# A layer with global attention and a ternary-weight FFN on 8 cores: query rows three pairs ahead in four buffers, the FFN's split visits over seven pairs

### Which function is being tuned?

```python
def layer(x, Wq, Wk, Wv, Wr, w_gate, w_up, w_down):   # x: 16 x 2048 x 1024, float32
    xn = layernorm(x)
    # attention with one global query and one global key for each sequence, SCALE = 1/32
    query, key, value = xn @ Wq, xn @ Wk, xn @ Wv
    alpha = softmax(query * SCALE, axis=-1)
    gq = sum(query * alpha, axis=1)
    p = gq[:, None, :] * key
    beta = softmax(p * SCALE, axis=-1)
    gk = sum(p * beta, axis=1)
    attn = query + (gk[:, None, :] * value) @ Wr
    # FFN, inner width 4096; weights rounded to -1, 0, 1 by their mean absolute value,
    # rows rounded to integers by the row's largest absolute value
    gate = silu(bitlinear(xn, w_gate)); up = bitlinear(xn, w_up)
    ffn = bitlinear(gate * up, w_down)
    return x + attn + ffn
```

### Which lines change?

- The query rows: `xnf` and `xn16` get four buffers each, and a pair's statistics, normalising and largest values are made one step earlier (statistics and normalising of pair r + 3, row maximum and rounding of pair r + 2, in step r). TensorE turns tile i + 4 after the product of tile i, in place of tile i + 2 ahead of it. The order of SyncE's stores and loads follows.
- The sums of the gate weights are spread over steps -1 to 11, those of the up weights over 12 to 23 (before: -1 to 14 and 15 to 25). The totals and means follow earlier, the first 16 quads start a step earlier, and the last of them are spaced otherwise. ScalarE in place of SyncE issues the loads of Wv and Wr.
- NA is 7: 14 units are spilled, and the 16 late quads are made in units 0 to 13 instead of 0 to 9.
- ScalarE takes the sums of the down weights as three single pieces between a unit's other work, in place of two together at its end. The loads of down quads are issued ahead of the store of the one before, and GpSimd rounds down quads at the end of a unit.

```diff
-NA = 5
+NA = 7
-QUAD_STEP = [16, 17, 18, 19, 20, 21, 22, 23, 27, 28, 28, 29, 29, 30, 31, 31]
-QUAD_UNIT = {16: 0, 17: 0, 18: 1, 19: 1, 20: 2, 21: 2, 22: 3, 23: 4, 24: 4, 25: 5, 26: 6, 27: 6, 28: 7, 29: 8, 30: 8,
-             31: 9}
+QUAD_STEP = [15, 16, 17, 18, 19, 20, 21, 22, 26, 27, 27, 28, 29, 29, 30, 31]
+QUAD_UNIT = dict(zip(range(16, 32), (0, 1, 2, 2, 3, 4, 5, 6, 6, 7, 8, 9, 10, 11, 12, 13)))
-GSUM = {r: 2 for r in range(-1, 15)}
-USUM = {r: 3 for r in range(15, 26)}
-USUM[25] = 2
+GSUM = {r: 3 if r % 2 else 2 for r in range(-1, 12)}
+GSUM[11] = 2
+USUM = {r: 2 if r < 16 else 3 for r in range(12, 24)}
...
-    xnf = ring("xnf", 2, D, F32, 116.0)
-    xn16 = ring("xn16", 2, D, BF16, 124.0)
+    xnf = ring("xnf", 2, D, F32, 116.0) + ring("xnf2", 2, D, F32, 62.0)
+    xn16 = ring("xn16", 2, D, BF16, 124.0) + ring("xn162", 2, D, BF16, 70.0)
...
             # ScalarE, query stage
-            for r in range(-2, 16):
+            for r in range(-3, 16):
+                if r + 3 < NP:
+                    odd_stat(r + 3)
+                for k in range(2):
...
+                    if r >= 0:
+                        if r == 8 and k == 1:
+                            evac(0)
+                        expo(2 * r + k)
+                        if r + 2 < NP:
+                            keep_xnT(2 * r + 4 + k)
+                    if k == 0 and r + 3 < NP:
+                        ln_exp(r + 3)
...
             # ScalarE, gate and up units
                 silu(si11, ad11, u, G11, 2 * p)
+                dsum_turn(u, 0)
...
-                if 12 <= u < 28:
-                    dsum_piece(2 * (u - 12))
-                    dsum_piece(2 * (u - 12) + 1)
...
             # VectorE, query stage
-            for r in range(-2, 16):
+            for r in range(-3, 16):
+                if r + 3 < NP:
+                    even_stat(r + 3)
                 if r >= 0:
                     soft_max(2 * r)
-                if r + 2 < NP:
-                    even_stat(r + 2)
+                if 0 <= r + 2 < NP:
+                    row_max(r + 2)
                 if r >= 0:
                     soft_weight(2 * r)
-                if 0 <= r + 1 < NP:
-                    row_max(r + 1)
                 if r >= 0:
                     soft_max(2 * r + 1)
-                if r + 2 < NP:
-                    neg_bias(r + 2)
+                if r + 3 < NP:
+                    neg_bias(r + 3)
...
             # GpSimd, query stage
-                    at(g, xi_done, t - 1)
-                    xnf_done.up(g.tensor_scalar(xnf[k], xbuf[t % 6], rstd(r)[:, k:k + 1], nb(r)[:, k:k + 1],
+                    at(g, xi_done, t - 3)
+                    xnf_done.up(g.tensor_scalar(xnf[t % 4], xbuf[t % 6], rstd(r)[:, k:k + 1], nb(r)[:, k:k + 1],
                                                 ALU.mult, ALU.add))
...
-            for r in range(-2, 16):
-                if 0 <= r + 1 < NP:
-                    rounded(r + 1)
-                if r + 2 < NP:
-                    normal(r + 2)
+            for r in range(-3, 16):
+                if r + 3 < NP:
+                    normal(r + 3)
+                if 0 <= r + 2 < NP:
+                    rounded(r + 2)
...
             # TensorE, query stage
             for i in range(64):
                 t = i % NT
-                if i + 2 < NT:
-                    turn(i + 2)
...
                 qk_done.up(last)
+                if i + 4 < NT:
+                    turn(i + 4)
```

More of the change, by code:

```diff
@@ L40 @@
 H_USES += [("new", u) for u in range(2 * NS, NU)]
-H_SLOT = [j % 4 for j in range(NS)] + [j % 5 for j in range(NS, len(H_USES))]
+H_SLOT = [j % 4 for j in range(NS)] + [(j + 60 - NS) % 5 for j in range(NS, len(H_USES))]
 H_OF = {use: j for j, use in enumerate(H_USES)}
@@ L118, in build_nc @@
     ident = sb("ident", [128, 128], BF16, 17.75)
-    late = sb("late", [128, 192], F32, 19.0)
+    late = sb("late", [128, 256], F32, 19.0)
     def sm(o, n=1):
@@ L150, in build_nc @@
     hinvv = late[:, 96:128]
[L151 to L154, removed]
+    hm = lambda p: late[:, 128 + 8 * (p % 9):136 + 8 * (p % 9)].rearrange("p (k c) -> p k c", c=4)
+    hmx = late[:, 200:202]
+    hrec = late[:, 202:204]
+    hsv = lambda p: late[:, 204 + 2 * (p % 2):206 + 2 * (p % 2)]
     junk = sb("junk", [128, D], BF16, 18.0)
@@ L362, in load_quad @@
                 qd_loaded[q].up(sp.dma_start(out=qst[q], in_=src[c * 4 + kb]), 16)
[L364 to L371, removed]
             def spread_total(w):
@@ L400, in sync_prog @@
             load_x(5)
-            for r in range(-1, 16):
+            for r in range(-2, 16):
                 if r >= 0:
@@ L404, in sync_prog @@
                     store_xnT(2 * r + 1)
[L405 to L409, removed]
+                if 0 <= r + 1 < NP:
+                    store_xi(2 * r + 2)
+                    store_xi(2 * r + 3)
+                if r + 5 < NP:
+                    load_x(2 * r + 10)
+                    load_x(2 * r + 11)
                 if 0 <= r < 4:
@@ L412, in sync_prog @@
                     load_wc(9 + 2 * r)
+                if r == 12:
+                    spread_total(0)
+                if r == 14:
+                    load_quad(0)
                 if r == 15:
-                    spread_total(0)
-                    load_quad(0)
                     load_quad(1)
-            nvr = 0
             for r in range(16, 32):
[L420 to L423, removed]
                 for n in range(2, 16):
@@ L426, in sync_prog @@
                         load_quad(n)
[L427 to L430, removed]
+                if r == 25:
+                    turn_gk(0)
+                if r == 24:
+                    spread_total(1)
             load_quad(16)
@@ L495, in sync_prog @@
                     n = 2 * (p - 7)
+                    if n < 16:
+                        load_dquad(n)
                     if n:
                         store_dquad(n - 1)
-                    if n < 16:
-                        load_dquad(n)
                 if c == 3 and 7 <= p < 15:
                     n = 2 * (p - 7)
+                    load_dquad(n + 1)
                     store_dquad(n)
-                    load_dquad(n + 1)
                 if NS < u <= 2 * NS:
@@ L520, in sync_prog @@
                         store_hq(2 * k + 1)
-                if u == 28:
+                if u == NS + 13:
                     spread_total(2)
@@ L681, in evac, with load_vr @@
                     gk_row.up(a.copy(gkr[32 * q:32 * q + 1, :], PS[32 * q:32 * q + 1, q * 256:(q + 1) * 256]))
+            def load_vr(k):
+                if k < 2:
+                    a.wait_ge(xi_done.h, NT)
+                    a.wait_ge(xn_turned.h, NT)
+                    a.wait_ge(xn16_done.h, NT)
+                else:
+                    a.wait_ge(vr_cast.h, k - 1)
+                src = wvT_h if k < 8 else wr_h
+                vr_loaded[k % 2].up(a.dma_start(out=vrst[k % 2], in_=src[(k % 8) * 128:(k % 8 + 1) * 128, :]), 16)
             def cast_vr(k):
@@ L689, in cast_vr @@
                 vr_cast.up(a.copy(WvT16[k] if k < 8 else Wr16[k - 8], vrst[k % 2]))
+                if k + 2 < 16:
+                    load_vr(k + 2)
             a.wait_ge(const_set.h, 3)
             nsum = ncast = 0
-            for r in range(-2, 16):
[L694 to L700, removed]
-                if r + 2 < NP:
-                    odd_stat(r + 2)
-                    ln_exp(r + 2)
-                if r == -2:
+            for r in range(-3, 16):
+                if r + 3 < NP:
+                    odd_stat(r + 3)
+                for k in range(2):
+                    if r == -1:
+                        keep_xnT(2 * k)
+                        keep_xnT(2 * k + 1)
+                    if r >= 0:
[6 more added lines that the diff above has]
+                        ln_exp(r + 3)
+                if r == -3:
                     for k in range(8):
@@ L708, in scalar_prog @@
                         sum_load(j)
[L709 to L712, removed]
                 if 0 <= r < 4:
@@ L719, in scalar_prog @@
                 nsum += todo
-                if r == 8:
-                    evac(0)
+            load_vr(0)
+            load_vr(1)
             for r in range(16, 32):
@@ L726, in scalar_prog @@
                         quad_keep(n)
+                if r == 16:
+                    evac(1)
+                expo(2 * r + 1)
+                if r == 24:
+                    evac(2)
                 todo = USUM.get(r, 0)
                 for j in range(nsum, nsum + todo):
-                    if j == nsum + 1:
-                        expo(2 * r + 1)
                     sum_piece(j)
                 nsum += todo
-                if todo < 2:
-                    expo(2 * r + 1)
                 for _ in range(VR.get(r, 0)):
@@ L737, in scalar_prog @@
                     ncast += 1
[L738 to L741, removed]
             evac(3)
@@ L767, in dsum_piece, with dsum_turn @@
                     dsum_load(j + 2)
```

(73 more changed lines are left out.)

### Where does the old version spend its time?

How to read it: one execution, slowest core, us unless ns; L and a number is a source line. 1 busy time by engine, 2 the same in 40 slices (tenths; PEclk the granted TensorE clock), 3 DMA queues, 4 the chain that set the end, 5 groups by cost and what they waited for, 6 DMA issues and landing times.

```text
span 2187.4 us, 26988 instructions; the slowest of 8 cores (2158.4 to 2187.4 us)
## 1 busy us (share of the span) xinstructions
PE 1688.0 (77%) x7552; PEld 740.3 (34%) x7552; DVE 1201.8 (55%) x1462; ACT 769.2 (35%) x1228; POOL 923.0 (42%) x693
## 2 busy tenths in 40 slices
PE   2345345486659788989999888898876899899998
PEld 1122122132224333333444333333332344344443
DVE  2434443386564988666657777777732333434333
ACT  4443343366321444556654444444410000000000
POOL 2443354262330765587657777777831000000000
PEclk9667767799879898999999999999988999999999
DMA  8554342798743545488443333333398575655652
GB/s 264 159 173 130 121 136 91 163 288 252 163 142 97 164 155 156 148 244 226 133 88 104 104 104 104 104 100 102 90 271 176 141 154 127 133 148 141 144 147 66
DMA packets 295059, 325.49 MB, mean 149 GB/s; under 512 B 188664, under 2 KB 236160, under 8 KB 285312
## 3 DMA queue, kind: packets, MB, share of 16 engines
q1 hardware_dynamic: 264960, 235.66, 39.6%
q10 hardware_dynamic: 29952, 88.09, 15.0%
HBM read 190.00 MB, written 89.14 MB: 128 GB/s over the span
## 4 chain that ended last, share of the span: by engine, by line
PE 31%; DMA 19%; DVE 15%; issue 12%; SPq 9%; POOL 6%; ACT 6%; DVEq 1%; ACTq 1%; POOLq 0%
PE P L1371 15%; PE P L1433 8%; SPq L565 8%; DMA hqT<-hq_d 7%; PE P L1341 4%; DMA sst<-wu 3%; PE P L1359 3%; DMA dst<-wd 3%; DMA hq_d<-hq 3%; DMA wbc<-wt_d 2%; DVE Wall L940 2%; DVE small L901 2%; DVE Wall L937 2%; DVE G L1040 1%; DVE small L909 1%
## 5 line engine op out<-in xcount | busy, mean ns | idle before, releaser
L1371 PE MATMUL P<-Wall,Sg 128*128 128x512 fp8e4 x2048 | 480.6, 386 | 67.6 <-DVE G L1040 62.7
L1371 PE MATMUL P<-Wall,xiT 128*128 128x512 fp8e4 x1536 | 362.2, 384 | 41.0 <-ACT U L752 35.9
L1243 POOL TENSOR_TENSOR hbuf<-hbuf,G 128x512 f32<-128x512 f32 x192 | 252.4, 1323 | 256.0 <-ACT G L756 255.3
L1371 PEld LDWEIGHTS P<-Wall,Sg 128*128 128x128 f16 x2048 | 198.5, 99 | 334.2 <-issue 117.7
L752 ACT COPY U<-P 128x512 f32<-128x512 f32 x384 | 212.7, 585 | 175.2 <-PE P L1371 109.3
L756 ACT ACTIVATE G<-G,late 128x512 f32<-128x512 f32 x192 | 139.1, 725 | 329.2 <-DVE G L1040 329.2
L1433 PE MATMUL P<-WD,Sd 128*128 128x512 fp8e4 x1024 | 235.0, 383 | 7.4 <-ACT V L838 5.4
L1371 PEld LDWEIGHTS P<-Wall,xiT 128*128 128x128 f16 x1536 | 149.9, 99 | 231.8 <-issue 59.3
L1433 PE MATMUL P<-WD,hqT 128*128 128x512 fp8e4 x768 | 176.7, 388 | 53.9 <-DMA hqT<-hq_d 52.7
L838 ACT COPY V<-P 128x512 f32<-128x512 f32 x48 | 28.1, 586 | 531.9 <-PE P L1433 524.9
L1301 PE MATMUL P<-ident,xn 128*128 128x128 bf16 x256 | 26.3, 266 | 222.3 <-POOL xn L1197 222.3
(11 more groups left out here) (103 smaller groups left out, 2081.3 us busy)
## 6 DMA issues: line engine op xcount, KB each, us to landing
hq_d<-hq SPq DMA_DIRECT2D x128, 256.0 KB, 3.6
xbuf<-x SPq DMA_DIRECT2D x32, 512.0 KB, 6.2
sst<-wg ACTq DMA_DIRECT2D x32, 512.0 KB, 4.7
sst<-wu ACTq DMA_DIRECT2D x32, 512.0 KB, 8.8
qst<-wg SPq DMA_DIRECT2D x16, 1024.0 KB, 10.3
qst<-wu SPq DMA_DIRECT2D x16, 1024.0 KB, 7.0
dsum<-wd ACTq DMA_DIRECT2D x32, 512.0 KB, 5.3
dst<-wd SPq DMA_DIRECT2D x16, 1024.0 KB, 7.1
```

The source lines that it names most:

```text
L1243: m.up(g.tensor_tensor(h, h, gt, ALU.mult))
L1371: last = te.matmul(ps, lhs[kb], wslot(w, c, kb, s), start=(fresh and kb == 0), stop=(kb == 3), skip_group_check=True)
```

### What were the times without the change?

| | before |
|---|---|
| median of three runs | 2169.65 us |
| profiled execution | 2188.94 us (span 2187.4 us, core 3) |
| TensorE matmul busy | 1688.0 us, 77% of the span |
| VectorE / ScalarE / GpSimd busy | 1201.8 / 769.2 / 923.0 us |
| HBM read and written by the core | 190.00 MB and 89.14 MB |
| query product of a tile, line L1341 | 4.67 us in the query stage |

### Faster or slower?

Change in run time: -4.9%.

The kernel after takes 2071.4 us, the median of four runs, beside 2173.78 us for the kernel before on the same chip: a ratio of 0.9508 with a 95% interval of 0.9433 to 0.9583, 4.9% faster.

What follows compares the result with a forecast made beforehand. The prediction took the query stage to be bound by a loop through all engines, none full. Its terms, 118 + 20 + 15 + 5 - 25 = 133 us less, gave 2037 us, with a range of 1990 to 2095 us.

Steps and rivals of the forecast that it cites:

- main term: Query stage: cutting the loop that two row buffers close through all engines saves 118 us over 15 pairs.
- a closed loop through all engines: Query stage: product, softmax, statistics, row maximum, rounding, normalising, turning, next product; a pair takes 23.9 us, no engine full.
- 16 us for a pair: Query stage after the change: about 16 us a pair in place of 23.9, set by ScalarE's and VectorE's program order.
- 118 us less in the stage gross: Query stage: 15 pairs, each 7.9 us shorter, before costs are taken off.
- 25 us given back for filling, DMA and spills: Costs: some 10 us for longer query pipeline filling and four more spills, perhaps 15 for fuller DMA in the query stage.
- The waits named: Query stage: ScalarE waits for VectorE's maxima twice in a pair, some 5 to 6 us in all.
- fuller DMA: Faster query stage: DMA needs 1.5 times its 38% share, which it has, costing perhaps 15 us.
- the wait for the first global query: End of the query stage: of TensorE's 24.7 us wait, 20 come back through less ScalarE summing ahead and an earlier mean.
- late quads (weight blocks) spread over 14 units: Early FFN units, VectorE fullest: 14 units instead of 10 for this work give perhaps 15 us.
- the down pieces and loads: FFN: the changed down-weight sums and down-quad loads give 5 us at most.
- a part of 10 us for filling and spills: Longer filling of the query pipeline and four more spills together cost some 10 us.

### Why was the prediction right in its main term and wrong in one part?

Forecast were 2037 us, between 1990 and 2095 us; measured were 2071.4 us, 102 us less than before where 133 had been forecast. The time lies inside the range, 34 us above the forecast.

**The main cause.** The forecast said that the query stage was a closed loop through all engines, because the rows had two buffers, and that more buffers and rows a step ahead would cut it. That is shown: with the query stage alone changed and all else as before, the kernel took 2080.28 us, 0.9547 of the kernel before, and its query stage 256.0 us in place of 352.4; the whole change gave 0.9508. TensorE's 205.7 us of waiting for normalised rows became 18.3 us.

**The new pair.** Forecast were 16 us for a pair: 10 us of ScalarE's or VectorE's work and 5 to 6 us in which ScalarE, by its program order, waits twice for VectorE's maxima; this made 118 us less in the stage gross, with 25 us given back for filling, DMA and spills. Measured were 16.5 us with two weight sums in the step and 17.3 to 17.6 with three, 18.6 us in three pairs where GpSimd also multiplies Wk, 18 to 24 us in the first four pairs and 10 to 14 in the last three; the stage fell by 89.6 us and began 3.7 us later. The waits named were there: in 100 us, six pairs, of the kernel after ScalarE waited 12 times for VectorE's maxima, 35.4 us in all, 5.9 us a pair:

```profile
ACT ebuf L634 <- DVE small L909: 35.4, 12, 5.0
```

ScalarE's program order sets the pair, as the forecast had it, but by a wait that it did not name and that can be taken out: 26.5 us in the same 100 us, in which VectorE waits for ScalarE. ScalarE does the weight sums and only then the statistics of the next odd tile, for which VectorE waits ahead of the next softmax. With the statistics put ahead of the sums the pair took 13.1 to 13.8 us and the kernel 2049.12 us, 0.9356 of the kernel before. This is the chain of waits in one pair of the kernel after (start us, us):

```profile
174.31 1.22 DVE small L909
...
176.88 0.90 ACT xnTr L643
177.78 1.06 ACT sst L621 x2
...
179.34 1.16 ACT sst L621 x2
...
181.12 1.16 ACT junk L591 x2
182.36 1.16 ACT junk L593 x2
183.57 0.05 issue
183.61 0.17 DVE small L881
```

After the softmax the chain runs through two sums (`sst`) and two statistics (`junk`) of ScalarE before VectorE goes on: 6.7 us from 176.88 to 183.57. DMA hardly bound these pairs: its share was 0.73 in the kernel after, more than the 0.57 that 1.5 times 0.38 gives, and 0.80 in the faster variant. It did bind at the start of the stage: there the chain on core 5 goes through

```profile
53.69 13.74 DMA wcst<-wk
94.31 11.14 DMA wcst<-wk
131.94 10.88 DMA xnT_d<-xnTr
```

(start us, us; two loads of Wk, a store of turned rows), and the first four pairs took 15 us more than four of 16.5 would, by the median of the cores. The forecast had given fuller DMA 15 us.

**The key stage.** Forecast were 20 us from the wait for the first global query and the earlier mean. The stage fell from 221.1 to 200.7 us, and with the query stage alone changed it stayed at 219.4 us, so it was the earlier sums, means and quads, with the loads of Wv and Wr moved to ScalarE, that did it. The wait fell from 24.7 to 6.7 us, and stayed at 26.1 with the query stage alone changed. The size was right. It has a price: the query stage is 6.8 us longer than in the kernel that kept two sums a step. The stage after it, of the products for J, fell by 8.0 us, for which the forecast had no term; the change also takes out a wait of ScalarE, ahead of the first unit, for the stores of J (57.1 us in the kernel before), and no run takes that apart.

**The step that failed: the FFN.** The forecast gave it 15 us for late quads (weight blocks) spread over 14 units and 5 us for the down pieces and loads. The first fourteen units did gain 22.1 us and the last thirty-five 15.9 us. But units 14 to 28, which the forecast didn't price beyond a part of 10 us for filling and spills, took 225.1 us in place of 176.0 and gave back 49.1, more than the other two together. That the total missed by no more is in part luck: the 8.0 us for J and 11 of the last 15.9 us stood in no term. What made those 15.9 us no run takes apart; with five split pairs, or with two sums a unit at its end, these units were as fast. The main cause is the new pace of the down-weight sums. They were two a unit, at its end; they are three, between its work, in the very units that also store two units' hq rows and load a spilled product each. At five split pairs with the new sums a second visit (a unit of a pair whose first products were spilled) took 17.1 us where before it took 14.2, so it isn't the seven pairs alone; with 30 of the 32 loads of the sums left out it took 14.3 us, and the kernel 2040.4 us, 0.9358 of the kernel before; with two sums at the end of a unit it took 14.8. A third buffer didn't help (18.0 us), nor did three at the end (17.9). Transfers pressed together lengthened each other: the store of an hq tile (a rounded row block) landed in 4.6 us beside these loads and in 2.8 us without them, and GpSimd, which has two hq buffers, waited 29.0 us for such stores where it waited 12.7. But that wait isn't the cost by itself: with three sums at the end GpSimd waited 2.0 us for stores and the units were as slow, while ScalarE waited 26.9 us for the loads; with a third buffer ScalarE waited for none and GpSimd 39.7 us. The loads are issued by ScalarE and the stores by SyncE. The Trainium skill, "DMA: Bandwidth & Descriptors", section "Issuing engines are not separate DMA queues", says that DMAs started by different engines run on the same 16 DMA engines and interleave; the landing times of this case agree.

Seven pairs in place of five change nothing in the sum: with five again the kernel took 2072.0 us (0.9518 of the kernel before), 30.5 us more in units 0 to 14 and 29.9 less in units 14 to 28. They also leave fewer units between the last late quad and the first down quad, so that a slower pace has no room: the kernels with two sums a unit had three in the last four of these units and were slow there, up to 26.3 us for one; with two at the end the kernel took 0.9455 of the kernel before, not clearly less than 0.9508. Why three sums cost as much as they do is open in part. DMA's share was 0.84 in the second visits of before, at 14.2 us a unit, and 0.77 in the slower ones of after, so it isn't a plain lack of bandwidth; how the loads' timing, GpSimd's two hq buffers and the order on SyncE share the cost was not taken apart.

### What carries over to other kernels?

When a buffer pair closes a loop through all engines, buffers and a reordering that makes its rows a step earlier can pay in full; the next limit was here the in-order program of one engine, and filler work (here weight sums) belongs behind whatever another engine waits for in the next step. Filler that loads from HBM has a pace, and a move of it has to be priced against the transfers of the units it lands in, unit by unit. A change that wins early and moves work later, as the seven split pairs did, has to be summed over both stretches.

### What did the runs show of the hardware?

A VectorE instruction on one column, which takes 0.16 us, took up to 3.04 us in the kernel after, and 3.09 with the query stage alone changed, when it fell beside GpSimd's work. The timeline of the kernel after, core 5 (start us, us):

```profile
252.00 2.07 POOL L1186 TENSOR_SCALAR xi<-xnf 128x1024 f16<-128x1024 f32 x2
...
253.35 2.82 DVE L883 SCALAR_TENSOR_TENSOR small<-small 128x1 f32<-128x1 f32 x1
254.02 2.14 POOL L1206 TENSOR_TENSOR WkS<-Wk,gqb 128x1024 bf16<-128x1024 bf16 x1
...
256.28 0.16 DVE L886 SCALAR_TENSOR_TENSOR small<-small 128x1 f32<-128x1 f32 x1
```

L883 ends at 256.17 us, as GpSimd's product does (254.02 + 2.14 = 256.16). On core 0 all eight long ones of this line (0.45 to 3.03 us) end within 16 ns of the end of a GpSimd instruction; in the kernel before the same line took 0.16 us in each of its 16 runs; there GpSimd comes after it, and waits for VectorE (195.5 us from 60 to 400 us). It stands on the pair's chain, and the pairs of 18.6 us are pairs with this product. The Trainium skill, "SBUF — State Buffer", section "SBUF: two separate sides", says that VectorE with two inputs in SBUF and GpSimd share a pair of ports under an exclusive lock and that the loser waits for the whole instruction; the trace agrees for VectorE as the one that waits, and shows it waiting past the end of one GpSimd instruction (254.07 us) and through the whole of the next.
